# Counts of turns in 32 bits, a product in two halves, and an output weight prepared by ScalarE and GpSimd

**Profile.** One profiled execution on the slowest core, in us unless ns is written; L12 is line 12 of the kernel. 1 busy time (PEld: TensorE's weight loads), 2 busy tenths in 40 slices (PEclk: granted clock), 3 DMA queues, 4 the chain that ended last, 5 costly groups with the idle time before them and its releaser, 6 DMA issues.

```text
span 1625.7 us, 19837 instructions; the slowest of 8 cores (1614.0 to 1625.7 us)
## 1 busy us (share of the span) xinstructions
PE 1527.0 (94%) x7184; PEld 685.2 (42%) x7184; DVE 936.1 (58%) x749; ACT 430.1 (26%) x541; POOL 599.5 (37%) x356
## 2 busy tenths in 40 slices
PE   4899999799896999999999899999999999999899
PEld 1444444344342444444444344444444444444344
DVE  3239999789887543553454752844543553454743
ACT  0247776466510111211211000332211211211000
POOL 3104556545201322322323335785323322323331
PEclk9999999899997999999999999999999999999999
DMA  9942225212043121121133855442121121123852
GB/s 196 156 117 38 42 40 91 45 27 33 27 130 111 55 72 47 61 72 51 57 98 97 243 139 134 77 73 53 62 71 46 62 72 48 60 98 98 249 130 78
DMA packets 72382, 140.33 MB, mean 86 GB/s; under 512 B 5984, under 2 KB 45536, under 8 KB 72160
## 3 DMA queue, kind: packets, MB, share of 16 engines
q1 hardware_dynamic: 44352, 90.81, 17.1%
q0 software_dynamic: 25632, 39.86, 15.4%
q10 hardware_dynamic: 2304, 8.39, 1.3%
HBM read 125.15 MB, written 28.57 MB: 95 GB/s over the span
## 4 chain that ended last, share of the span: by engine, by line
PE 66%; DVE 13%; issue 9%; DMA 8%; ACT 2%; SPq 1%; DVEq 0%; POOL 0%; ACTq 0%; POOLq 0%
PE ps L538 53%; PE ps L435 8%; DVE mem L832 4%; DVE bnd L827 2%; DMA wkp_sb<-w_kp 2%; PE ps L413 2%; DVE n L819 2%; DMA accb<-acc_d 2%; PE ps L405 1%; PE ps L462 1%; DMA wg<-k12t 1%; DMA h_d<-st 1%; DMA accb<-x_fm 1%; DVE wo_sb L850 1%; SPq L1229 1%
## 5 line engine op out<-in xcount | busy, mean ns | idle before, releaser
L538 PE MATMUL ps<-h_sb,wg 128*128 128x512 f16 x1792 | 407.4, 381 | 11.3 <-DVE po L882 10.2
L1140 POOL TENSOR_TENSOR ws<-wg,ws 128x2048 fp8e4<-128x2048 fp8e4 x39 | 149.8, 3840 | 527.8 <-DVE ws L912 527.8
L538 PE MATMUL ps<-t_sb,ws 128*128 128x512 f16 x1280 | 293.6, 383 | 8.2 <-DVE accb L976 8.2
L963 DVE TENSOR_TENSOR X<-ps,X 128x512 f32<-128x512 f32 x96 | 65.7, 684 | 380.7 <-PE ps L538 380.7
L538 PEld LDWEIGHTS ps<-h_sb,wg 128*128 128x128 fp8e4 x1792 | 175.7, 98 | 225.8 <-issue 16.6
L435 PE MATMUL ps<-xn_sb,w 128*128 128x512 f16 x1024 | 231.0, 381 | 7.6 <-POOL w L1092 5.3
L1135 POOL TENSOR_TENSOR ws<-wg 128x2048 fp8e4<-128x2048 fp8e4 x39 | 149.5, 3833 | 134.9 <-DVE wg L899 101.9
L538 PEld LDWEIGHTS ps<-t_sb,ws 128*128 128x128 fp8e4 x1280 | 126.2, 99 | 162.8 <-issue 15.0
L1092 POOL TENSOR_TENSOR w<-k0r 128x1024 fp8e4<-128x1024 fp8e4 x64 | 147.8, 2311 | 71.7 <-DMA k0r<-k0b 60.7
L538 PE MATMUL ps<-t_sb,w 128*128 128x512 f16 x640 | 146.3, 382 | 10.6 <-DVE X L963 7.1
L435 PEld LDWEIGHTS ps<-xn_sb,w 128*128 128x128 fp8e4 x1024 | 98.9, 98 | 134.8 <-issue 20.2
(11 more groups left out here) (106 smaller groups left out, 1360.0 us busy)
## 6 DMA issues: line engine op xcount, KB each, us to landing
wg<-k12t SPq DMA_DIRECT2D x40, 768.0 KB, 4.5
h_d<-st SPq DMA_DIRECT2D x30, 384.0 KB, 2.8
w<-k12t SPq DMA_DIRECT2D x40, 256.0 KB, 4.8
xt<-x_tm SPq DMA_DIRECT2D x16, 512.0 KB, 13.2
k0r<-k0t POOLq DMA_DIRECT2D x64, 128.0 KB, 2.7
k0r<-k0b POOLq DMA_DIRECT2D x64, 128.0 KB, 2.8
acc_d<-ob SPq DMA_DIRECT2D x8, 1024.0 KB, 4.2
accb<-acc_d SPq DMA_DIRECT2D x16, 512.0 KB, 5.9
```

The source lines that it names most:

```text
L538: mm = e.matmul(ps, lhsT=w[:, kc, :], rhs=operand(nm, i, kc), start=(kc == 0 and nm in ("P1", "P2", "P5")), stop=(kc == 15), skip_group_ch ...
L963: e.tensor_tensor(x[:], bank(key), x[:], op=ALU.add).then_inc(drained[U[key][1]], 1)
L1140: e.tensor_tensor(ws[g][:, 2, :], a12, ws[g][:, 0, :], op=ALU.subtract, saturate=False).then_inc(r_s34, 1)
```

**Timings so far.**

| What | Number |
|---|---|
| Median of 3 runs | 1632.2 us (1632.18 to 1634.09) |
| Profiled execution | 1627.22 us, span 1625.7 us (the cores 1614.0 to 1625.7 us) |
| TensorE busy in the span | 1527.0 us (94%) |
| VectorE, ScalarE, GpSimd busy in the span | 936.1 us, 430.1 us, 599.5 us |
| Chain that ended last, by engine | PE 66%, DVE 13%, issue 9%, DMA 8%, ACT 2% |
| VectorE lines of the steps in that chain | mem L832 4%, bnd L827 2%, n L819 2%, wo_sb L850 1% |
| VectorE busy from 240 to 280 us | 38.27 of 40 us, TensorE 39.70 |
| TensorE idle from 280 to 320 us | 11.68 of 40 us (28.32 busy), granted clock 0.87 |
| Two first-layer groups of TensorE in a row where it waits for nothing | they start at 318.51 and 327.14 us: 8.63 us a step |

**Task.**

```python
xn = layernorm(x)
key, value, query = xn @ Wk + bk, xn @ Wv + bv, xn @ Wq + bq
key_phase   = tanh(key @ Wkp + bkp) * phase_scale
query_phase = tanh(query @ Wqp + bqp) * phase_scale
mem_real = cumsum(value * cos(key_phase))      # within chunks of 64 tokens
mem_imag = cumsum(value * sin(key_phase))
r = (mem_real * cos(query_phase) + mem_imag * sin(query_phase)) / sqrt(1024)
attn = xn + (layernorm(r) * ln_g + ln_b) @ Wo + bo
h = relu(s0 * [xn, -xn] @ sign(k0)) * 2
h = relu(s1 * h @ sign(k1)) * 2
out = x + attn + s2 * h @ sign(k2)             # sign: +1 where the bit is set, -1 elsewhere
```

**Patch.** The counts of turns are written as 32-bit integers instead of 16-bit ones, in a tile that now shares its upper half with the product `bnd`; waits keep the two apart, one of them between the reduction of the next step and the product of this one. The product of value and cosine, one operation that read the value twice through a broadcast, becomes two operations of 512 elements. ScalarE scales the output weight, three pieces per step from step 18 on, where VectorE scaled four at a time; GpSimd subtracts the mean in steps 21 to 23, after its own work of the step, where VectorE did so in steps 22 to 24.

```diff
--- before.py
+++ after.py
@@ -244,13 +244,12 @@
     assert o == O_TMP
     th = [sb(f"th{i}", [128, 2, 512], F32, o + 4096 * i) for i in range(2)]
     o += 8192
-    n16 = sb("n16", [128, 2, 512], I16, o)
-    o += 2048
+    n32 = sb("n32", [128, 2, 512], I32, o)
+    bnd = sb("bnd", [128, 2, 512], BF16, o + 2048)
+    o += 4096
     cs = [sb(f"cs{i}", [128, 2, 2, 512], F16, o + 4096 * i) for i in range(2)]
     o += 8192
     vb = [sb(f"vb{i}", [128, 512], BF16, o + 1024 * i) for i in range(2)]
-    o += 2048
-    bnd = sb("bnd", [128, 2, 512], BF16, o)
     o += 2048
     mem = [sb(f"mem{i}", [128, 2, 512], F32, o + 4096 * i) for i in range(2)]
     o += 8192
@@ -598,7 +597,7 @@
             key = ("v", u)
             full(e, key)
             if u >= 2:
-                e.wait_ge(r_bound, u - 1)
+                e.wait_ge(r_bound, 2 * u - 2)
             e.activation(vb[u % 2][:], bank(key), AF.Identity, bias=col("bv", c)).then_inc(drained[U[key][1]], 1)
 
         def sin_cos(u):
@@ -641,6 +640,9 @@
             sin_cos(u)
             if u + 1 < NU:
                 v_evac(u + 1)
+            if U_BIAS <= u < U_BIAS + 3:
+                for kc in range(3 * (u - U_BIAS), min(3 * (u - U_BIAS) + 3, 8)):
+                    e.activation(wor[:, kc, :], wor[:, kc, :], AF.Identity, scale=col("lng", kc)).then_inc(r_wog, 1)
             if u + 1 == U_SUM:
                 key = ("wosum",)
                 full(e, key)
@@ -816,17 +818,20 @@
             t = th[u % 2][:]
             emptied(e, ("k", u))
             emptied(e, ("q", u))
-            e.tensor_scalar(n16[:], t, col("psn", c), None, op0=ALU.mult).then_inc(r_turns, 1)
+            if u >= 2:
+                e.wait_ge(r_scan, u - 1)
+            e.tensor_scalar(n32[:], t, col("psn", c), None, op0=ALU.mult).then_inc(r_turns, 1)
             e.wait_ge(r_turns, u + 1)
-            e.scalar_tensor_tensor(t, t, col("psn", c), n16[:], op0=ALU.mult, op1=ALU.subtract).then_inc(r_red, 1)
+            e.scalar_tensor_tensor(t, t, col("psn", c), n32[:], op0=ALU.mult, op1=ALU.subtract).then_inc(r_red, 1)
 
         def memory(u):
             m = mem[u % 2]
             emptied(e, ("v", u))
             e.wait_ge(r_cos, u + 1)
-            e.tensor_tensor(bnd[:], vb[u % 2][:, None, :].to_broadcast([128, 2, 512]), cs[u % 2][:, 0, :, :],
-                            op=ALU.mult).then_inc(r_bound, 1)
-            e.wait_ge(r_bound, u + 1)
+            e.wait_ge(r_red, min(u + 2, NU))
+            for i in range(2):
+                e.tensor_tensor(bnd[:, i, :], vb[u % 2][:], cs[u % 2][:, 0, i, :], op=ALU.mult).then_inc(r_bound, 1)
+            e.wait_ge(r_bound, 2 * u + 2)
             if u >= 2:
                 e.wait_ge(r_ret, u - 1)
             e.tensor_tensor_scan(m[:].rearrange("p a t -> p (a t)"), mask[:], bnd[:].rearrange("p a t -> p (a t)"),
@@ -843,16 +848,7 @@
                 ln_norm(u + 3)
             if u + 1 < NU:
                 turns(u + 1)
-            if U_SUM < u < U_SUM + 4:
-                emptied(e, ("wosum",))
-                full(e, ("q", u + 1))
-                for kc in range(3 * (u - U_SUM) - 3, min(3 * (u - U_SUM), 8)):
-                    e.tensor_tensor(wo[:, kc, :], wor[:, kc, :], wsum[:], op=ALU.add).then_inc(r_woc, 1)
             memory(u)
-            if U_BIAS <= u < U_BIAS + 2:
-                full(e, ("wobias",))
-                for kc in range(4 * (u - U_BIAS), 4 * (u - U_BIAS) + 4):
-                    e.tensor_scalar(wor[:, kc, :], wor[:, kc, :], col("lng", kc), None, op0=ALU.mult).then_inc(r_wog, 1)
         emptied(e, ("wobias",))
         e.tensor_tensor(tcol("bwo", 0, 8), tcol("bwo", 0, 8), cols[:, C["bo"]:C["bo"] + 8],
                         op=ALU.add).then_inc(r_mul, 1)
@@ -1121,6 +1117,11 @@
                 diff0(u + 3)
             if u + 6 < 32:
                 load_k0(u + 6)
+            if U_SUM <= u < U_SUM + 3:
+                emptied(e, ("wosum",))
+                full(e, ("q", u + 2))
+                for kc in range(3 * (u - U_SUM), min(3 * (u - U_SUM) + 3, 8)):
+                    e.tensor_tensor(wo[:, kc, :], wor[:, kc, :], wsum[:], op=ALU.add).then_inc(r_woc, 1)
 
         def weight_sum(nm, i):
             g = parity(i)
```

**Outcome.** The edit hardly moved the run time (+0.43%).

The changed kernel took 1640.41 us (median of 9 runs) where the kernel before took 1632.18 us beside it. The ratio is 1.0043, with a 95% interval of 1.0027 to 1.0060: about 7 us slower. The medians count disturbed runs too, the ratio leaves them out; hence the 7 us, not the difference of the medians.

What follows compares the result with a forecast made beforehand. In the attention stage VectorE and GpSimd, which exclude each other, were taken to set each step's end together. Terms +5 - 7 + 9 = +7 us gave 1639 us, range 1630 to 1648 us.

Steps and rivals of the forecast that it cites:

- +5 for the steps: Attention steps: a second fixed part for the halves and the reduction wait ending its overlap, over some 30 steps, +5 us.
- -7 for the scaling of the output weight on ScalarE: Output weight: scaling leaves VectorE, for which TensorE waited 10.42 us; -7 us, part of it from the clock.
- +9 for its centring: Output weight: eight additions take GpSimd 16 to 20 us, paid in full, w comes late; +9 us.
- VectorE and GpSimd exclude each other: Attention stage: while GpSimd reads SBUF, VectorE's operations stand still, and the other way round; bnd 2.49 us against 0.68.
- a late w: Centring steps: three additions per step put GpSimd late with the next w, for which TensorE waits; within the +9 us.
- the rival that the additions merely make GpSimd's loads and w late: Spread-additions run: additions free in GpSimd's idle time, steps about 9.15 us, time about 1633 us; no chance given.
- strongest counter-case: Centring: additions hide in TensorE's lead of three steps, only the shorter weight wait counts; about 1626 us; chance of faster 0.17.
- 5 to 6 us that were forecast: Ahead of the column sums: two scalings behind the last value evacuation still hold TensorE some 5 to 6 us.
- the clock: Output weight scaling: part of the -7 us comes from a clock that need not dip; no separate size.
- 0.15 us per step where w hides the wait and 0.35 us where it doesn't: Attention steps: cost of the product's second fixed part plus the new wait on the reduction, over some 30 steps.
- That 32 bits bring nothing: Counts of turns: 1024 elements stay and the following operation's operands stay in SBUF, so no gain from 32 bits.

**Why the prediction was right, and which of its terms were off.**

The prediction was: slower by 7 us, to 1639 us, made up of +5 for the steps (32-bit counts, their waits, the product in halves), -7 for the scaling of the output weight on ScalarE and +9 for its centring, the subtraction of the mean, on GpSimd. The kernel was measured at 1640.41 us, ratio 1.0043.

**The main cause: the centring of the output weight on GpSimd, worth +7 us.** With the centring alone put back on VectorE the kernel took 1628.34 us beside 1627.35 us for the kernel before (ratio 1.0001); with it on GpSimd the ratio is 1.0043. The prediction's reason was that VectorE and GpSimd exclude each other while both read SBUF, so that a move from one to the other saves nothing and the slower engine makes the sum longer. The centring is eight additions. They take 8 x 2.11 = 16.9 us on GpSimd and 8 x 1.16 = 9.3 us on VectorE, a difference of 7.6 us; the steps concerned grew by 52.77 - 45.90 = 6.9 us. The sum itself shows in the steps: the seven from scan 21 to scan 28 would take 7 x 9.15 = 64.05 us without centring, and took 80.22 us with it on GpSimd (16.2 us more) and 73.34 us with it on VectorE (9.3 us more). The prediction had +9: it took an addition at 2 to 2.5 us from the shorter operation that adds two results, and the measured 2.11 us lies at the lower end. The Trainium skill says, on the page "SBUF — State Buffer", section "Who interferes with whom", that a VectorE instruction with two SBUF inputs contends with a GpSimd instruction that reads SBUF; the trace agrees, with mem, VectorE's multiplication behind the scan, at 2.91 us beside an addition and 1.23 us without one.

**How the loss reaches the end was put too narrowly.** The prediction let TensorE wait for a late w, the weights that GpSimd prepares for the first layer. The chain of the changed kernel, its slowest core (start us, us, what), runs through VectorE's stretched operations instead:

```profile
339.75 7.47 DVE bnd L833 x2
347.38 2.30 DVE mem L837
...
361.75 2.64 DVE n L823
364.49 2.98 DVE th L825
367.56 3.46 DVE bnd L833 x2
371.17 2.30 DVE mem L837
```

TensorE does idle, but its waits are not on this stretch of the chain. The groups of the changed kernel from 315 to 420 us show two such waits, for w, even shorter than before the change (5.0 us then), and a new one for the value weights, whose load GpSimd issued behind its additions:

```profile
L434 PE MATMUL ps<-xn_sb,w 128*128 128x512 f16 x161 | 36.8, 381 | 5.4 <-POOL w L1088 4.2 <-ACT wsum_sb L649 1.3
...
L468 PE MATMUL ps<-xn_sb,wv 128*128 128x512 f16 x80 | 20.6, 404 | 7.4 <-DMA wv<-w_v 7.4
```

When the additions were spread over seven steps, at most two in a step, the wait for the value weights fell to 4.1 us and the time did not fall (ratio 1.0047). Alone that only speaks against the rival that the additions merely make GpSimd's loads and w late, as some wait stayed (5.3 us for w). The steps with a single addition settle it: they took 10.83 us instead of 9.15, longer by the same 1.68 us by which VectorE's mem was stretched. So the prediction's strongest counter-case, that the additions would hide in TensorE's lead of three steps, did not come about.

**The scaling on ScalarE: the direction was right, the size too large.** Predicted -7 us; with this part alone the kernel ran at 1623.25 us beside 1627.35 us for the kernel before, ratio 0.9972, which is -4.6 us. TensorE's wait ahead of the column sums fell from 10.42 to 5.77 us, inside the 5 to 6 us that were forecast, and this fall of 4.65 us is as much as the whole gain. The step that failed is the clock, which was to give the rest: it was to "need not dip", and it dipped all the same after the shorter wait. The changed kernel on core 3, in the stretch that holds most of the column sums (us; then busy time of PE, PEld, DVE, ACT and POOL; the granted clock, as a share of full speed, stands third from the end):

```profile
312.00:318.00 6.00, 4.74 (x15) 1.72 (x14) 5.62 (x5) 1.02 (x1) 2.99 (x3) 0.73 0.28 44
318.00:330.00 12.00, 12.00 (x58) 5.43 (x56) 3.34 (x6) 6.11 (x8) 4.87 (x5) 1.00 0.29 46
```

Part of the stretch was at the lower of the two clock levels, 1.2 instead of 2.4 GHz; in the kernel before the same 6 us on this core had 0.71 where these have 0.73. During the sums alone the granted clock was 0.58 with only the scaling moved (6.18 us) and 0.66 in the kernel before (5.39 us), so the shorter wait won nothing there.

**The steps: +5 us was about right, by sizes that were each somewhat too large.** The prediction had 0.15 us per step where w hides the wait and 0.35 us where it doesn't. Measured were 0.07 us (9.15 against 9.08) and 0.26 us (10.00 against 9.74). Eleven steps are of the longer kind, so its sizes add up to some 7 us and not to the +5 that it wrote; the measured sizes add up to some 4 us. That +5 came close is partly luck. With the 32-bit counts, the waits and the halves alone the kernel was slower by 0.36%, 5.9 us (interval 3.4 to 8.3). Of what each longer step lost, the wait on the reduction has 0.19 us and the second operation of the product 0.07 us. That 32 bits bring nothing was forecast and held. On a second small operation the Trainium skill states, on "VectorE: DVE Perf Modes", section "The TRN2 errata — SBUF-src ops pay a fixed extra latency per instruction", a fixed 58 cycles per operation from SBUF to SBUF, and some 150 measured for an operation by itself; at the page's 0.96 GHz that is an estimate of 0.06 to 0.16 us, and the trace, where the second half follows right behind the first, shows 0.07.

The parts timed alone, +0.36% for the steps and -0.28% for the scaling, and the centring, 1.0043 less 1.0001 or +0.42%, add up to +0.50%; the whole measured +0.43%, within the intervals.

**What to carry to other kernels.**

Work that moved from VectorE to GpSimd was not off VectorE's path here, where both read SBUF. Where rows show operations of the two stretched beside each other, add up the times of both engines in the step. Move work to an engine that does not stand still with them, as ScalarE did here with the scaling (1.13 to 1.14 us for every piece, -4.6 us), not to one that merely shows idle time (the centring, +7 us). Before a tile is shared to make room, price the wait that this needs: here it was 0.19 us in each step in which nothing else held the product back. And a wait of TensorE that is new and long, like the 7.46 us for the value weights, isn't the cause until a run that shortens it gets faster; here one shortened it to 4.1 us and got no faster.

**What the runs showed of the hardware that was not expected.**

- Between two halves GpSimd can step in, and it then keeps VectorE out for its whole row of operations: the additions start 0.47 us behind the first half, run three in a row (6.34 us), and both halves together take 7.44 us. In the last attention step a whole product was not held up: in the kernel before it took 0.69 us, although GpSimd's sum started 0.23 us behind its start; with only the product split, the two halves took 1.83 us at the same place. Beside the additions themselves a whole product was not tried.
- The scan excludes GpSimd as well. An addition issued 0.87 us after a scan's start took 3.35 us instead of 2.11, and in the kernel before a scan beside GpSimd's sum took 3.10 us instead of 2.29.
- The time of the 16 matmuls of the column sums goes with the clock granted during them: 5.39 us at 0.66 in the kernel before, 5.93 us at 0.60 in the changed one, 6.18 us at 0.58 with the scaling alone. The wait ahead of them does not settle it: over the six cores whose 16 matmuls are all on record they took 5.10 to 5.76 us behind 10.4 to 10.5 us of waiting (kernel before), 5.09 to 6.47 us behind 10.9 to 11.0 us (32-bit counts, waits and halves alone), and 5.55 to 6.10 us behind 5.8 to 5.9 us (changed kernel). Why the clock rises sooner on one core than on another stays open.
